# Separate engine programs for the first graph of a two-block graph-attention kernel

**Profiler page.** How to read it: one execution, slowest core, us unless ns; L and a number is a source line. 1 busy time by engine, 2 the same in 40 slices (tenths; PEclk the granted TensorE clock), 3 DMA queues, 4 the chain that set the end, 5 groups by cost and what they waited for, 6 DMA issues and landing times.

```text
span 1773.3 us, 45859 instructions
## 1 busy us (share of the span) xinstructions
PE 1732.5 (98%) x13338; PEld 1639.5 (92%) x13338; DVE 1394.4 (79%) x4365; ACT 997.4 (56%) x2860; POOL 575.2 (32%) x902
## 2 busy tenths in 40 slices
PE   7999999999999999999999999999999999999975
PEld 7999999999999999999999999999999999999964
DVE  4778778888778888778888778888778888778873
ACT  3366655566655566655566655565655565655554
POOL 2223324333324333324333324333324333334312
PEclk9999999999999999999999999999999999999987
DMA  5123232223232223332223332223232223332212
GB/s 181 40 67 93 77 86 61 71 72 92 77 86 60 71 72 92 77 85 60 72 73 92 77 83 62 71 74 92 77 80 63 72 74 92 77 78 66 72 47 72
DMA packets 132124, 136.75 MB, mean 77 GB/s; under 512 B 21632, under 2 KB 119680, under 8 KB 132096
## 3 DMA queue, kind: packets, MB, share of 16 engines
q1 hardware_dynamic: 132096, 136.41, 28.7%
HBM read 48.24 MB, written 12.58 MB: 34 GB/s over the span
## 4 chain that ended last, share of the span: by engine, by line
PE 93%; DVE 2%; SPq 1%; issue 1%; ACT 1%; POOL 1%; DMA 0%; POOLq 0%; DVEq 0%; ACTq 0%
PE psum L357 23%; PE psum L359 23%; PE psum L358 23%; PE psum L391 10%; PE psum L526 5%; PE psum L408 5%; SPq L294 1%; PE psum L494 1%; PE psum L417 1%; PE psum L483 1%; ACT probs_sb L711 0%; POOL act_lo_sb L1185 0%; PE psum L378 0%; DVE scores_sb L1046 0%; DMA xt_raw_sb<-xt 0%
## 5 line engine op out<-in xcount | busy, mean ns | idle before, releaser
L711 ACT ACTIVATE probs_sb<-scores_sb,neg_max_sb 128x256 f32<-128x256 f32 x768 | 381.9, 500 | 116.5 <-DVE neg_max_sb L1046 116.5
L1046 DVE CUSTOM_DVE_ANT_0 scores_sb<-psum,amask_sb 128x256 f32<-128x256 f32 x768 | 291.2, 419 | 121.0 <-PE psum L526 103.0
L357 PE MATMUL psum<-act_hi_sb,w_hi_sb 128*128 128x256 f32 x1152 | 335.5, 291 | 7.5 <-issue 4.9
L358 PE MATMUL psum<-act_lo_sb,w_hi_sb 128*128 128x256 f32 x1152 | 327.2, 284 | 0.0
L359 PE MATMUL psum<-act_hi_sb,w_lo_sb 128*128 128x256 f32 x1152 | 327.2, 284 | 0.0
L391 PE MATMUL psum<-ident_sb,probs_sb 128*128 128x128 f32 x1536 | 230.3, 278 | 5.8 <-ACT probs_sb L711 4.6
L357 PEld LDWEIGHTS psum<-act_hi_sb,w_hi_sb 128*128 128x128 f32 x1152 | 221.0, 192 | 8.8 <-issue 6.8
L358 PEld LDWEIGHTS psum<-act_lo_sb,w_hi_sb 128*128 128x128 f32 x1152 | 221.6, 192 | 0.0
L359 PEld LDWEIGHTS psum<-act_hi_sb,w_lo_sb 128*128 128x128 f32 x1152 | 221.4, 192 | 0.0
L391 PEld LDWEIGHTS psum<-ident_sb,probs_sb 128*128 128x128 f32 x1536 | 178.9, 141 | 25.9 <-ACT probs_sb L711 11.7
L700 ACT ACTIVATE qk_sb<-psum,bqk_col_sb 128x256 fp32r<-128x256 f32 x192 | 80.6, 471 | 207.3 <-PE psum L359 207.3
(11 more groups left out here) (111 smaller groups left out, 4415.4 us busy)
## 6 DMA issues: line engine op xcount, KB each, us to landing
qk_stack_sb<-qk_sb SPq DMA_DIRECT2D x1152, 64.0 KB, 2.0
xt_raw_sb<-xt SPq DMA_DIRECT2D x32, 384.0 KB, 3.4
x_rows_sb<-x SPq DMA_DIRECT2D x32, 384.0 KB, 3.1
out<-o_sb SPq DMA_DIRECT2D x32, 384.0 KB, 2.7
adj_rows_sb<-adj SPq DMA_DIRECT2D x32, 256.0 KB, 2.6
adjt_rows_sb<-adjt SPq DMA_DIRECT2D x32, 256.0 KB, 2.6
scores_sb<-w_gnn SPq DMA_DIRECT2D x2, 576.0 KB, 6.8
probs_sb<-w_gnn SPq DMA_DIRECT2D x2, 576.0 KB, 8.0
```

Source lines behind the costliest of these rows:

```text
L357: nc.tensor.matmul(dst, a_hi, b_hi, start=first, stop=False)
L358: nc.tensor.matmul(dst, a_hi, b_lo, start=False, stop=False)
L711: last = nc.scalar.activation(probs[:, k % 3, i, :], scores[:, k % 3, i, :], ACT.Exp, bias=neg_max[:, k, i:i + 1], scale=-1.0, accum_out=p ...
L1046: last = nc.vector.tensor_tensor_reduce(out=scores[:, h % 3, i, :], in0=ring("qk", h)[:, i * S:(i + 1) * S], in1=amask[:, i, :], scale=-1. ...
```

**Starting point.**

| | before |
|---|---|
| median of 3 runs | 1775.24 us (1773.95 to 1777.82) |
| the profiled execution's own time | 1775.53 us |
| its span | 1773.3 us |
| PE (TensorE matmul) busy | 1732.5 us, 98% |
| PEld (TensorE weight load) busy | 1639.5 us, 92% |
| DVE (VectorE) busy | 1394.4 us, 79% |
| ACT (ScalarE) busy | 997.4 us, 56% |
| POOL (GpSimd) busy | 575.2 us, 32% |
| share of PE in the chain that ended last | 93% |

**Task.**

```python
def L0(h, adj):                       # 32 graphs, 256 nodes, 384 features, 2 layers
    adj_tri = triu(adj, k=1); diag_mask = triu(adj, k=0) - adj_tri
    for l in range(2):
        m_left  = einsum('bsh,oh->bso', h, W_left[l])
        m_right = einsum('bsh,oh->bso', h, W_right[l])
        u_left  = einsum('bih,bjh->bij', h, m_left) / sqrt(384)
        u_right = einsum('bih,bjh->bij', h, m_right) / sqrt(384)
        u = u_left * (adj_tri + diag_mask) + u_right * swapaxes(adj_tri, 1, 2)
        e = exp(u) * adj
        attention = e / (e.sum(axis=2) + 1e-10)
        h = relu(layer_norm(attention @ (h @ W_lin[l] + b_lin[l]), ln_a[l], ln_b[l]))
    return h

def L1(x, adj):                       # the same arrays seen as graphs, 12 heads of 32
    q, k, v = heads(x @ Wq + bq), heads(x @ Wk + bk), heads(x @ Wv + bv)
    scores = where(adj > 0, q @ k.T / sqrt(32) + beta * adj, -9e15)
    return softmax(scores) @ v

x = layernorm(x + L0(x, adj))
x = layernorm(x + L1(x, adj))
```

**Change tried.** The first pass, in which graph 0 has TensorE to itself, gets a program of its own on ScalarE, VectorE and TensorE.

- W_left and W_right of layer 0 are loaded, split and waited for in three parts of 128 rows each (`load_parts`, `weight_part`); the load of W_lin is issued once W_left has landed.
- TensorE does the left projections of all three feature chunks, and then the right ones (`project_side`); the order of `bilinear(layer, 1)` and `project(layer, 4)` is exchanged.
- The input split of graphs 0 and 1 goes from GpSimd to ScalarE (high part, `round_x`) and VectorE (low part, `low_x`).
- The layer 0 exponentials of graph 0 are masked and split by VectorE alone (`first_exponentials`).
- The remaining weights are split in other places: W_left of layer 1 after `normalise_hidden`, the others behind it, and WV in the second pass.
- `keep_clock` runs 20 and 6 times instead of 20, 5 and 7.

The diff, cut to its core:

```diff
 
             def load_weight(m):
 
-                if m >= STAGING:
-                    sp.wait_ge(w_lo_ready, m - STAGING + 1)
+                if STAGING <= m < STAGING + PARTED:
+                    sp.wait_ge(part_lo, DC * (m - STAGING + 1))
+                elif m >= STAGING:
+                    sp.wait_ge(w_lo_ready, m - STAGING - PARTED + 1)
                 src = w_gnn[m // 3, m % 3] if m < WQ else w_qkv[m - WQ]
                 sp.dma_start(raw[m % STAGING].rearrange("p (c o) -> p c o", o=D),
                              src.rearrange("(c p) o -> p c o", p=P)).then_inc(w_loaded[m % STAGING], 16)
 
+            def load_parts(m):
+                for k in range(DC):
+                    sp.dma_start(raw[m][:, k * D:(k + 1) * D],
+                                 w_gnn[m // 3, m % 3, k * P:(k + 1) * P, :]).then_inc(part_loaded[m][k], 16)
+
             load_xt(0)
-            for m in range(3):
-                load_weight(m)
+            load_parts(LEFT)
+            load_parts(RIGHT)
+            sp.wait_ge(part_loaded[LEFT][DC - 1], 16)
+            load_weight(LIN)
             load_adj(0)
             load_adjt(0)
             load_weight(3)
@@ -423,8 +436,6 @@
 
                     if not gnn:
                         return
-                    if isinstance(n, int) and n == 0:
-                        pe.wait_ge(w_lo_ready, 3 * layer + (2 if f < 3 else 3))
                     what = f"proj{layer}"
                     wait_shared_free(pe, what, f, t, n, gat, gnn)
...
@@ -531,6 +542,43 @@
                 def transpose_head(h):
                     if gat:
                         head_transpose(h, t)
+
+                def project_side(layer, side, f):
+
+                    if side == LEFT:
+                        wait_shared_free(pe, f"proj{layer}", f, t, n, gat, gnn)
+                    half = 1 if side == LEFT else 0
+                    mat = 3 * layer + side
+                    for k in range(DC):
+                        if layer == 0:
+                            pe.wait_ge(part_lo, DC * side + k + 1)
+                            pe.wait_ge(sig["xt_lo"], count("xt_lo", n, k + 1))
+                        else:
+                            pe.wait_ge(w_lo_ready, mat - PARTED + 1)
+                            pe.wait_ge(sig["h_lo"], count("h_lo", n, k + 1))
+                        last = feature_rows(shared(f"proj{layer}", f)[:, half * S:(half + 1) * S], mat, f,
+                                            act_hi, act_lo, k)
+                    if side == RIGHT:
+                        last.then_inc(sig["proj_filled"], 1)
+
+                if not gat:
+                    for layer in range(LAYERS):
+                        for side in (LEFT, RIGHT):
+                            for f in range(DC):
+                                project_side(layer, side, f)
+                        pe.wait_ge(w_lo_ready, 3 * layer + LIN - PARTED + 1)
+                        project(layer, 3)
+                        bilinear(layer, 0)
+                        bilinear(layer, 1)
+                        project(layer, 4)
+                        context(layer, 0)
+                        context(layer, 1)
+                        if layer == 0:
+                            keep_clock(20)
+                            transpose_hidden(0)
+                            transpose_hidden(1)
+                            keep_clock(6)
+                    return
 
                 project(0, 0)
                 if older:
@@ -554,15 +602,11 @@
                     transpose_values(2, t - 1)
                 context(0, 0)
                 context(0, 1)
-                if not gat:
-                    keep_clock(20)
                 query_key(1)
                 query_key(2)
                 values(0)
                 transpose_hidden(0)
                 transpose_hidden(1)
-                if not gat:
-                    keep_clock(5)
                 values(1)
                 head_scores(0)
                 head_scores(1)
@@ -592,8 +636,6 @@
                 project(1, 4)
                 transpose_head(6)
                 head_scores(9)
-                if not gat:
-                    keep_clock(7)
                 context(1, 0)
                 transpose_head(7)
                 head_scores(10)
@@ -618,13 +660,24 @@
         @block.scalar
         def _(act):
             def weight(m):
-                act.wait_ge(w_loaded[m % STAGING], 16 * (m // STAGING + 1))
+                act.wait_ge(w_loaded[m % STAGING], 16 * (m // STAGING + (m % STAGING >= PARTED)))
                 flat = raw[m % STAGING]
                 if m == WQ:
                     nc.scalar.mul(flat, flat, float(HD) ** -0.5).then_inc(q_scaled, 1)
                     act.wait_ge(q_scaled, 1)
                 nc.scalar.activation(w_hi[:, m, :, :].rearrange("p c o -> p (c o)"), flat, ACT.Copy)\
                     .then_inc(w_hi_ready, 1)
+
+            def weight_part(m, k):
+                act.wait_ge(part_loaded[m][k], 16)
+                nc.scalar.activation(w_hi[:, m, k, :], raw[m][:, k * D:(k + 1) * D], ACT.Copy).then_inc(part_hi, 1)
+
+            def round_x(g, k):
+
+                act.wait_ge(sig["xt_loaded"], count("xt_loaded", g, 16))
+                act.wait_ge(sig["proj_filled"], count("proj_filled", g, 0))
+                act.wait_ge(sig["u_filled"], count("u_filled", g, 0))
+                nc.scalar.activation(act_hi[:, k, :], xt_raw[:, k, :], ACT.Copy).then_inc(sig["xt_hi"], 1)
 
             def copy_transposed(h, g):
...
@@ -720,6 +768,40 @@
                 def copy_head(h):
                     if gat and h not in PT_ON_VECTOR:
                         copy_transposed(h, t)
+
+                if not gat:
+                    for k in range(DC):
+                        round_x(n, k)
+                        weight_part(LEFT, k)
+                    for k in range(DC):
+                        weight_part(RIGHT, k)
+                    weight(LIN)
+                    project(0, 0)
+                    project(0, 1)
+                    project(0, 2)
+                    weight(3)
+                    project(0, 3)
+                    exponential(0, 0)
+                    weight(4)
+                    project(0, 4)
+                    exponential(0, 1)
+                    weight(5)
+                    act.wait_ge(const_loaded, 16 * 7)
+                    nc.scalar.mul(bqk_col[:, 0:DC], bqk_col[:, 0:DC], float(HD) ** -0.5).then_inc(bias_scaled, 1)
+                    act.wait_ge(bias_scaled, 1)
+                    hidden_state()
+                    weight(WQ)
+                    project(1, 0)
+                    weight(WK)
+                    project(1, 1)
+                    project(1, 2)
+                    project(1, 3)
+                    exponential(1, 0)
+                    project(1, 4)
+                    exponential(1, 1)
+                    for k in range(DC):
+                        round_x(n + 1, k)
+                    return
 
                 project(0, 0)
                 project(0, 1)
@@ -736,25 +818,18 @@
                     copy_values(1, t - 1)
                     copy_values(2, t - 1)
                 split_exponential(1)
-                first_weight(3)
+                if isinstance(t, int) and t == 0:
+                    weight(WV)
                 query_key(0)
-                first_weight(4)
...
@@ -837,17 +909,24 @@
 
             def weight(m):
 
-                dve.wait_ge(w_hi_ready, m + 1)
+                dve.wait_ge(w_hi_ready, m - PARTED + 1)
                 flat = raw[m % STAGING]
                 hi, lo = (w[:, m, :, :].rearrange("p c o -> p (c o)") for w in (w_hi, w_lo))
                 nc.vector.tensor_tensor(lo, flat, hi.bitcast(F32), ALU.subtract).then_inc(w_lo_ready, 1)
 
+            def weight_part(m, k):
+
+                dve.wait_ge(part_hi, DC * m + k + 1)
+                nc.vector.tensor_tensor(w_lo[:, m, k, :], raw[m][:, k * D:(k + 1) * D], w_hi[:, m, k, :].bitcast(F32),
+                                        ALU.subtract).then_inc(part_lo, 1)
+
+            def low_x(g, k):
+
+                dve.wait_ge(sig["xt_hi"], count("xt_hi", g, k + 1))
+                nc.vector.tensor_tensor(act_lo[:, k, :], xt_raw[:, k, :], act_hi[:, k, :].bitcast(F32),
+                                        ALU.subtract).then_inc(sig["xt_lo"], 1)
+
             def steps(t, n, gat, gnn, more, older):
-
-                def first_weight(m):
-
-                    if not gat:
-                        weight(m)
 
                 def additive_mask():
 
@@ -905,6 +984,18 @@
                     nc.vector.tensor_tensor(e_lo[:, j, :], e(j), e_hi[:, j, :].bitcast(F32), ALU.subtract)\
                         .then_inc(sig["e_lo1"], 1)
 
+                def first_exponentials(j):
+
+                    dve.wait_ge(sig["exp_done"], count("exp_done", n, j + 1))
+                    dve.wait_ge(sig["adjt_loaded"], count("adjt_loaded", n, 16))
```

(90 more changed lines are left out.)

**Estimate beforehand.** TensorE bounds the span, but in the first pass chains through VectorE, ScalarE and GpSimd do. The terms 5.5 + 4 + 3.7 - 0.5 = 12.7 us saved give 1762.5 us, expected between 1758 and 1768.5 us.

**After the run.** The kernel now needs 0.56% less time.

The changed kernel takes 1765.94 us (median, 1765.09 to 1768.39) against 1775.8 us before. The ratio is 0.9944, with a 95% interval of 0.9932 to 0.9956: 9.9 us less, between 7.8 and 12.1 us. It was forecast at 1762.5 us (1758 to 1768.5).

A forecast was written before the change was run, and what follows sets the result against it.

The forecast's parts named there:

- The opening: Start of the first pass: TensorE's first projection starts near 6.3 us instead of 11.16 us, counted as 5.5 us shorter.
- The middle: First pass, from the exponentials to layer 1: shorter VectorE operations replace GpSimd ones, root under 1 us; about 4 us shorter.
- The hand-over to graph 1: From the last low part of the exponentials to graph 1's first projection: 5.2 us becomes about 1.5 us, 3.7 us shorter.
- splitting WV in the second pass: Work added on VectorE in the second pass: about 1.4 us, of which 0.5 us was counted as a cost.
- The way to a slower kernel: Second pass loses more than the first gains, clock falls in new gaps; near 1780 us; slower by over 0.2%: 0.03.

**Why the prediction was right, and where its terms were off.**

The kernel became faster because its first pass, in which one graph has TensorE to itself and chains through the other engines set the pace, became shorter by 6.6 to 7.9 us in two traces; behind it the program takes as long as before (1698.0 to 1698.4 us against 1698.4 us), so the saving reaches the end. By time it is 9.9 us (1775.8 to 1765.94 us, ratio 0.9944, 0.9932 to 0.9956). The forecast, 1762.5 us, had the direction and the place right and was 3.4 us too low. It added up three stretches of the first pass; one was right, one went the other way, and one came out right for a wrong reason, which is luck.

**The opening (forecast: 5.5 us shorter).** The first scores of layer 0 came 5.1 us sooner in one trace and 5.7 us in another. Matrices in parts let TensorE start at 7.1 us or sooner instead of 11.16 us, without a gap, so that its first matmuls follow each other every 0.12 us and not every 0.21 us. The forecast start, 6.3 us, was a little early. With the opening alone put back to whole matrices TensorE started at 11.9 us and the first scores came 6.45 us later than in the changed kernel, yet the kernel took 1769.4 us, only 2.2 to 3.4 us more than two timings of the changed kernel, because a wait behind it went away.

**The middle (forecast: 4 us shorter).** This term failed, in sign: from the first scores to layer 1 it took 16.7 us before and 16.9 to 18.7 us in four traces that share the changed middle. The step that failed is the assumption that only the durations of the chain change. The operations did get as short as forecast (root 0.73 us for 1.75 us, two GpSimd operations replaced). But ScalarE, which works in order, now came to the splitting of matrix 4 (W_right of layer 1) at 18.8 us, before its load had landed at 22.0 us, and stood there with an exponential behind it whose input was ready at 20.8 us.

Both sides of this wait come from the change. The shorter opening brought ScalarE there sooner. And the load came later: SyncE holds W_lin's load, and all behind it, until W_left has landed, so that matrix 4 was issued at 13.3 us in place of 9.5 us; in the kernel before it had landed at 18.8 us, just when ScalarE now wants it. The prediction counted the wait of W_lin for its own load but not what stands behind it in the queue. No run takes this hold away alone, so how much of the wait it makes is not shown; by an estimate from the landing times of the two traces of the changed kernel (22.0 and 20.6 us, with ScalarE free at 18.8 and 18.1 us), a load landing at 18.8 us as before would leave a wait of under 1 us.

Behind the wait, TensorE idled 3.84 us in place of 1.85 us, its clock was at 1.2 GHz for 6.8 us in place of 3.4 us, and the 20 matmuls without use ran 6.3 us in place of 5.05 us and past the moment at which their successor was ready, by 1.8 us. Splitting matrix 4 behind the exponential, one line moved, cut the middle to 14.0 us, 2.7 us under the old one, and the kernel to 1763.1 us. With whole matrices in the opening, where matrix 4 is still split ahead of the exponential but has landed in time, the middle is 14.0 us as well. So ScalarE's wait, with the fall of the clock behind it, is what turned the middle; in the trace it costs 4.7 us, of which 2.5 us are the later exponential and 2.2 us the low clock: 0.5 us in the matmuls ahead of the ones without use, the rest in these, which ran on. In the other traces of the same middle the low clock costs 1.1 to 2.4 us. With 12 useless matmuls instead of 20 the 2.2 us were gone from the middle of the trace, in part because the clock was low for a shorter time there, but the kernel took 1767.5 us, no less than with 20.

The 1763.1 us are 12.6 us under the kernel before (1775.67 us, timed beside it), as much as the whole forecast gain of 12.7 us. That the two agree so well is in part chance: the first pass of that trace is 11.4 us shorter than before, and its middle by 2.7 us and not by 4 us.

**The hand-over to graph 1 (forecast: 3.7 us shorter, less 0.5 us for splitting WV in the second pass).** The stretch from layer 1's last exponentials to the low parts of x1 shrank by 3.8 us, as forecast, but the working behind the 3.7 us was wrong twice. The forecast took 59.23 us for the start of graph 1's first projection, which started at 57.02 us; 59.23 us is its third part. From the start of the last low part to this third part it took 5.2 us before and 2.4 us after, 2.8 us less; the remaining 1 us comes behind it, where the clock was low in the kernel before (from 59.4 us) and is not after. And the forecast gave the gain to the engines that split the input. With GpSimd splitting graph 1's input again the stretch was 1.3 us longer, which the time (1767.2 us) doesn't resolve. With WV also split in the first pass again the stretch was 2.9 us longer still, as long as before the change, and the kernel took 1769.8 us, 2.6 us more than the changed kernel timed beside it. So about two thirds come from moving the split of WV, which the forecast had as a cost, and one third from the other engines.

In the first pass this VectorE operation of 1.4 us ran beside GpSimd's input split and held it up: in the kernel before, a low part took 1.72 us there and 0.73 us otherwise. With this operation back in the first pass, graph 1's first projection started 0.9 us later, and the granted clock was at 1.2 GHz for the projections of graph 1, which took 2.0 us more. In the second pass the same operation falls into time that VectorE has nearly free, and no loss shows in the time to the end. The Trainium skill has the mechanism: SBUF — State Buffer, section "SBUF: two separate sides", says that VectorE and GpSimd share one pair of ports, and that whichever starts first, a VectorE operation with two SBUF inputs or a GpSimd one that reads SBUF, keeps it for its whole instruction. The traces agree as far as they go: a GpSimd cast took 1.28 us beside such an operation and 0.40 us without.

**The way to a slower kernel** (the second pass loses more than the first gains, and the clock falls in new gaps, so that the matmuls without use run longer than the wait they fill) was half real: these matmuls did outlast their wait, in a gap that was not new but about twice as long, while the second pass lost nothing.

**What stays open.** The traces show the first pass 6.6 and 7.9 us shorter, the medians 9.9 and 9.7 us. About 0.5 us lies outside the span: a launch takes 2.2 us more than its span before and 1.7 us more after. The profiled execution of the changed kernel was also the slowest of its four (1768.39 us; the others 1765.1 to 1765.95 us). The last graph, alone on TensorE like the first, took 57.5 to 60.9 us in eight traces of one and the same code, and the middle varies by 1.9 us with ScalarE's wait and the clock. Which of these made up the rest in the runs without a profile wasn't seen.

**What to carry to other kernels.**

When the start of a program is shortened, the loads behind it do not come sooner, and a wait put into the queue that issues them makes all later ones come later still (here 3.8 us). Go through every in-order engine, the one that issues loads too, and look for an instruction that waits for a load while ready work stands behind it. Put such work, like splitting a weight that is needed ten microseconds later, behind the chain. And size filler matmuls by the clock they will really run at: a pile written for a short gap at the high clock becomes the bottleneck itself once the gap grows and the clock falls.

**What the runs showed of the hardware.**

- TensorE's granted clock had two levels, 0.50 and 1.00 of 2.4 GHz. After idling 1.33 us it stayed at 1.0 in the two kernels without ScalarE's wait. Where a gap of 1.04 us followed one of 1.33 us (WV in the first pass) it fell in the second. After idling 2.90 to 3.95 us it was at 0.5 in five traces, for 6.8 us in two (idle 3.84 and 3.06 us) and for 3.4 us in three (2.90, 3.95 and 3.10 us), although TensorE was busy again. In the kernel before it also fell in a gap of 1.85 us that came 1.3 us behind one of 0.42 us. So the length of the gap alone does not tell. A 128x256 matmul follows the one before after 0.12 us at the high and 0.21 us at the low level.
- A GpSimd operation on SBUF beside a VectorE operation with two SBUF inputs waits for much of that one: a cast 1.28 us for 0.40 us, a low part 1.72 us for 0.73 us, a root 1.75 us for 0.73 us. A cast that started 0.14 us ahead of such an operation took its usual 0.40 us, and the VectorE operation 1.47 us for 1.35 us.
- The load of matrix 4, 576 KB, issued among the loads of the start (9.5 to 13.3 us), landed 8.6 to 10.1 us after its issue in eight traces. A load of the same size issued at 34.7 us in the kernel before took 3.8 us.
- Where TensorE is not dense, the clock differs between traces of the same code: the last graph ran at a mean of 0.67 in one and 0.77 in another and took 3.4 us more.
